# Audio tower layer: quantisation factors on GpSimd, heads turned back in a row, weights prepared in the attention block

### Which function is being tuned?

```python
def layernorm(x, g=1, b=0):    # over the last axis
    return (x - mean(x)) / sqrt(var(x) + 1e-5) * g + b
def act_quant(x):
    s = 127.0 / clip(max(abs(x), -1), 1e-5, None)
    return clip(round(x * s), -128, 127) / s
def weight_quant(w):
    s = 1.0 / clip(mean(abs(w)), 1e-5, None)
    return clip(round(w * s), -1, 1) / s
def bitlinear(x, w, b):
    xn = x * rsqrt(mean(x * x, -1) + 1e-5)
    return act_quant(xn) @ weight_quant(w).T + b

h = ((ewma(x) + ewma_reversed(x)) * 0.5) @ W.T + tok_b          # 375 x 256 per batch
n = layernorm(h)
q, k, v = bitlinear(n, wq, bq), bitlinear(n, wk, bk), bitlinear(n, wv, bv)  # 16 and 8 heads of 16
o = softmax(q @ k.T / 4) @ v
h = h + bitlinear(layernorm(o, ln_g, ln_b), wo, bo)
m = layernorm(h)
p = silu(act_quant(m) @ weight_quant(wg).T) * (act_quant(m) @ weight_quant(wu).T)   # 1024 wide
h = h + act_quant(p) @ weight_quant(wd).T
```

### What was edited?

Four things change together. The factors and scales of both attention quantisations move from VectorE to GpSimd, and the largest value of three tiles comes from one reduction. The head tiles `back0` to `back2` take slots 3 to 5, the token product is split into three uses, and several other uses and extras move. `prepare_weights` is gone: the small weights are made in iteration -3 of the attention stage, the large ones in iterations -2 and -1, in tiles that lie in rows of `resid` not yet used.

```diff
-    (4, "qkv0", PROJECT),
-    (5, "back1", OUTPUT),
-    (6, "qkv1", PROJECT),
-    (7, "qkv2", PROJECT),
-    (8, "back2", OUTPUT),
-    (9, "tok01", EMBED),
+    (4, "back1", OUTPUT),
+    (5, "back2", OUTPUT),
+    (6, "qkv0", PROJECT),
+    (7, "qkv1", PROJECT),
+    (8, "tok0", EMBED),
+    (9, "qkv2", PROJECT),
     (10, "kT", PROJECT),
-    (11, "tok2", EMBED),
     (12, "q0T", PROJECT),
-    (13, "q1T", PROJECT),
-    (16, "shift0", MAXIMA),
+    (13, "tok1", EMBED),
+    (14, "tok2", EMBED),
+    (16, "q1T", PROJECT),
+    (18, "shift0", MAXIMA),
...
# sync: order of the loads
+            sp.dma_start(qkv_f, qkv_t...).then_inc(small_loaded, 16)
+            sp.dma_start(wo_f, wo_t...).then_inc(small_loaded, 16)
# x of batch 0 follows, then tokw, vec, qk_bias
# tensor
+                if isinstance(it, int) and it == -EMBED:
+                    pe.wait_ge(small_sums, 4)
+                    nc.tensor.matmul(maxima_ps[:, 0, 0:4], ones, sums[:, 0:4], start=True, stop=True).then_inc(small_total, 1)
+                    pe.wait_ge(vectors_loaded, 48)
+                if isinstance(it, int) and it == -PROJECT:
+                    pe.wait_ge(big_sums, 3)
+                    nc.tensor.matmul(maxima_ps[:, 1, 0:3], ones, sums[:, 4:7], start=True, stop=True).then_inc(big_total, 1)
# scalar: extras
-                (2, 1): [(centre_heads, 0, OUTPUT), (square_heads, 0, OUTPUT), (centre_heads, 1, OUTPUT)],
-                (3, 1): [(copy_heads, 0, SCORES)],
-                (4, 0): [(square_heads, 1, OUTPUT)],
-                (4, 1): [(centre_heads, 2, OUTPUT), (square_heads, 2, OUTPUT)],
-                (6, 0): [(centre_tokens, 0, EMBED)],
-                (6, 1): [(copy_heads, 1, SCORES)],
-                (7, 0): [(centre_tokens, 1, EMBED), (centre_tokens, 2, EMBED)],
-                (8, 0): [(square_affine, 0, OUTPUT), (square_affine, 1, OUTPUT), (square_affine, 2, OUTPUT)],
-                (8, 1): [(square_tokens, 0, EMBED), (square_tokens, 1, EMBED), (square_tokens, 2, EMBED)],
+                (1, 0): [(centre_heads, 0, OUTPUT)],
+                (1, 1): [(centre_heads, 1, OUTPUT), (square_heads, 0, OUTPUT)],
+                (2, 1): [(centre_heads, 2, OUTPUT), (square_heads, 1, OUTPUT)],
+                (3, 1): [(square_heads, 2, OUTPUT), (copy_heads, 0, SCORES), (centre_tokens, 0, EMBED)],
+                (6, 0): [(square_tokens, 0, EMBED)],
+                (6, 1): [(copy_heads, 1, SCORES), (square_affine, 0, OUTPUT), (square_affine, 1, OUTPUT), (centre_tokens, 1, EMBED)],
+                (7, 0): [(centre_tokens, 2, EMBED), (square_affine, 2, OUTPUT), (square_tokens, 1, EMBED)],
+                (8, 1): [(square_tokens, 2, EMBED)],
# scalar: start
+                if isinstance(it, int) and it == -PROJECT:
+                    total_halves(WU, 0)
+                    total_halves(WD, 1)
...
+                if isinstance(it, int) and it == -MAXIMA:
+                    make_ternary(WG)
+                    make_ternary(WU)
+                    make_ternary(WD)
# vector
-            def largest(t, src, amax, inverse, done, b):
+            def largest(src, amax, inverse, done, b):
-                nc.vector.tensor_reduce(amax[:, t:t + 1], src[:, t, :], axis=AX.X, op=ALU.max,
+                nc.vector.tensor_reduce(amax[:, :], src[:, :, :], axis=AX.X, op=ALU.max,
...
-                (0, 1): [(scan, 0, EMBED)],
-                (1, 3): [(scan, 1, EMBED)],
-                (5, 0): [(scale_heads, 0, OUTPUT)],
-                (5, 3): [(scale_heads, 2, OUTPUT)],
-                (6, 0): [(scale_heads, 1, OUTPUT)],
-                (7, 1): [(largest_head, 0, OUTPUT), (largest_head, 1, OUTPUT)],
-                (7, 3): [(largest_head, 2, OUTPUT), (largest_token, 1, EMBED)],
-                (8, 0): [(largest_token, 0, EMBED)],
-                (8, 3): [(head_factors, 0, OUTPUT)],
-                (10, 0): [(largest_token, 2, EMBED)],
-                (10, 1): [(token_factors, 0, EMBED)],
+                (0, 0): [(scan, 0, EMBED)],
+                (2, 3): [(scan, 1, EMBED)],
+                (4, 1): [(scale_heads, 0, OUTPUT)],
+                (5, 1): [(scale_heads, 1, OUTPUT)],
+                (6, 1): [(scale_heads, 2, OUTPUT)],
+                (7, 2): [(largest_heads, 0, OUTPUT)],
+                (10, 0): [(largest_tokens, 0, EMBED)],
...
+                if isinstance(it, int) and it == -EMBED:
+                    total_small()
+                if isinstance(it, int) and it == -PROJECT:
+                    total_big()
+                    round_big()
...
+                    if isinstance(it, int) and it == -EMBED and n == 3:
+                        scale_small()
# gpsimd
+            def factors(small, amax, amax_ready, steps, step_count, scaled, b, first):
...
+                tt(gain, small[:, small.shape[1] - 6, :], half_power, ALU.pow).then_inc(steps, 1)
+                wait_alone(pool, steps, done(2), passed)
+                ts(limit, gain, MAX_FACTOR, 0.0, ALU.mult, ALU.add).then_inc(steps, 1)
+                tt(top, gain, amax[:, :], ALU.mult).then_inc(scaled, 1)
+                wait_alone(pool, steps, done(3), passed)
+                for t in range(TILES):
+                    last = ts(factor[:, t:t + 1], inverse[:, t:t + 1], 127.0, limit[:, t:t + 1], ALU.mult, ALU.min)
+                last.then_inc(scaled, 1)
```

More of the change, by code:

```diff
@@ L52 @@
 MAGIC = 12582912.0
+LATE = 60
 SPREAD = float(E)
@@ L125, in prepare_weights @@
         sb = lambda n, s, d: ctx.enter_context(nc.sbuf_tensor(n, s, d))
[L126 to L132, removed]
+        vec = lambda n: w.vec[:, VEC[n][0]:VEC[n][1]]
+        rows = lambda t0, n: resid[:, t0:t0 + n, :].rearrange("p t e -> p (t e)")
+        down_b = rows(LATE + 32, 4).bitcast(BF16).rearrange("p (j e) -> p j e", j=NJ)
+        gu_b = rows(LATE + 24, 8).bitcast(BF16).rearrange("p (h n) -> p h n", h=HALVES)
+        down_f = rows(LATE + 16, 8).rearrange("p (j e) -> p j e", j=NJ)
+        gu_f = rows(LATE, 16).rearrange("p (h n) -> p h n", h=HALVES)
+        qkv_f = rows(LATE - 4, 4).rearrange("p (h n) -> p h n", h=HALVES)
+        wo_f = rows(LATE - 6, 2).rearrange("p (h n) -> p h n", h=HALVES)
+        ones = rows(LATE - 7, 1)[:, 0:128]
         sums = sb("sums", [128, 7], FP32)
@@ L135, in prepare_weights @@
         inverse = sb("inverse", [128, 7], FP32)
-        ones = sb("ones", [128, 128], FP32)
-        loaded = [sem(f"w_loaded{i}") for i in range(4)]
+        source = {WQ: qkv_f[:, :, 0:E], WK: qkv_f[:, :, E:E + KV], WV: qkv_f[:, :, E + KV:E + 2 * KV], WO: wo_f[:, :, :],
+                  WG: gu_f[:, :, 0:INNER], WU: gu_f[:, :, INNER:2 * INNER], WD: down_f[:, :, :]}
+        ternary = {WQ: w.qkv[:, :, 0:E], WK: w.qkv[:, :, E:E + KV], WV: w.qkv[:, :, E + KV:E + 2 * KV], WO: w.wo[:, :, :],
+                   WG: gu_b[:, :, 0:INNER], WU: gu_b[:, :, INNER:2 * INNER], WD: down_b[:, :, :]}
@@ L138, in prepare_weights @@
+        size = {WQ: E * E, WK: E * KV, WV: E * KV, WO: E * E, WG: E * INNER, WU: E * INNER, WD: E * INNER}
+        SMALL, BIG = (WQ, WK, WV, WO), (WG, WU, WD)
         small_loaded = sem("w_small_loaded")
-        ones_set = sem("w_ones_set")
+        big_loaded = [sem(f"w_big_loaded{i}") for i in range(2)]
+        vectors_loaded = sem("w_vectors_loaded")
         ident_zero = sem("w_ident_zero")
         constants_set = sem("w_constants_set")
-        sums_ready = sem("w_sums_ready")
-        halves_ready = sem("w_halves_ready")
+        small_sums = sem("w_small_sums")
@@ L149, in prepare_weights @@
[L149 to L258, removed]
@@ L415, in iteration @@
                 s, m, c, d = it + SCORES, it + MAXIMA, it + PROJECT, it + EMBED
+                if isinstance(it, int) and it == 0:
+                    sp.wait_ge(big_saved, 32)
                 if live(it, EMBED):
@@ L460, in work @@
                 work_bank_free(name, it)
-                if name in ("tok01", "tok2"):
-                    if name == "tok01":
+                if name.startswith("tok"):
+                    t = int(name[3])
+                    if t == 0:
                         pe.wait_ge(average_ready, b + 1)
-                    for i, t in enumerate((0, 1) if name == "tok01" else (2,)):
-                        last = nc.tensor.matmul(work_ps[0:P, E * i:E * (i + 1)], average[:, tile_cols(t)], w.tokw[:, :],
-                                                start=True, stop=True)
+                    last = nc.tensor.matmul(work_ps[0:P, 0:E], average[:, tile_cols(t)], w.tokw[:, :], start=True, stop=True)
                 elif name in ("x0", "x1"):
@@ L689, in slot, with total_halves, make_ternary @@
                     empty(name, it)
-            def iteration(it, parity):
+            def total_halves(i, load):
+                act.wait_ge(big_loaded[load], 16)
+                for h in range(2):
+                    n = source[i].shape[1] // 2
+                    at = 2 * (i - WU) + h
```

(106 more changed lines are left out.)

133 lines of the change are left out of this document (70 added, 63 removed).

### What does the profiler show before the change?

How to read it: one execution, slowest core, us unless ns; L and a number is a source line. 1 busy time by engine, 2 the same in 40 slices (tenths; PEclk the granted TensorE clock), 3 DMA queues, 4 the chain that set the end, 5 groups by cost and what they waited for, 6 DMA issues and landing times. The chain is left out here.

```text
span 1850.8 us, 38440 instructions
## 1 busy us (share of the span) xinstructions
PE 1609.7 (87%) x10466; PEld 945.8 (51%) x10466; DVE 1471.8 (80%) x3622; ACT 1358.0 (73%) x2701; POOL 1086.1 (59%) x1742
## 2 busy tenths in 40 slices
PE   0489999999999999999999999999983989898987
PEld 0244455555455554454555445554432666666665
DVE  4378888888888888888888888888733778777875
ACT  3237877878877787877787887787673777777775
POOL 1335656666656656665666665665424676777774
PEclk9999999999999999999999999999895999999999
DMA  3223332333332333333333333233200001011011
GB/s 143 79 81 94 98 101 81 97 95 93 95 102 81 93 99 89 97 96 88 91 99 83 96 103 91 81 97 92 77 2 34 26 25 33 27 31 29 29 32 35
DMA packets 115014, 139.57 MB, mean 75 GB/s; under 512 B 8581, under 2 KB 101349, under 8 KB 114466
## 3 DMA queue, kind: packets, MB, share of 16 engines
q1 hardware_dynamic: 114978, 139.15, 26.8%
HBM read 68.81 MB, written 70.31 MB: 75 GB/s over the span
## 5 line engine op out<-in xcount | busy, mean ns | idle before, releaser
L717 DVE TENSOR_REDUCE maxima<-maxima_ps 125x1 f32<-125x375 f32 x1536 | 793.3, 541 | 113.8 <-PE maxima_ps L526 105.6
L592 ACT ACTIVATE probs<-scores_ps 125x750 f32<-125x750 f32 x768 | 590.0, 791 | 65.6 <-PE scores_ps L543 61.6
L526 PE MATMUL maxima_ps<-k_stack,q_stack 96*125 96x375 bf16 x1536 | 543.1, 360 | 78.3 <-DVE maxima L717 62.9
L526 PEld LDWEIGHTS maxima_ps<-k_stack,q_stack 96*125 96x125 bf16 x1536 | 209.3, 137 | 451.5 <-DVE maxima L717 340.0
L543 PE MATMUL scores_ps<-q_stack,k_stack 99*125 99x375 bf16 x1536 | 378.7, 328 | 2.1 <-ACT probs L592 1.8
L559 PE MATMUL heads_ps<-probs,values 125*32 125x375 f32 x3072 | 325.9, 496 | 0.0
L543 PEld LDWEIGHTS scores_ps<-q_stack,k_stack 99*125 99x125 bf16 x1536 | 211.1, 139 | 33.6 <-ACT probs L592 7.2
L1247 DVE SCALAR_TENSOR_TENSOR f_product<-gate_up_ps,f_gate_up_scale,f_silu 125x512 f32<-125x512 f32 x192 | 138.4, 748 | 83.3 <-ACT f_silu L1189 82.5
L1126 PE MATMUL gate_up_ps<-f_gu,f_x_ints_t 128*125 128x512 bf16 x768 | 184.7, 383 | 0.6 <-ACT f_x_ints_t L1208 0.6
L1317 POOL TENSOR_SCALAR f_product_ints<-f_product,f_product_small 125x1024 f32<-125x1024 f32 x96 | 107.6, 1121 | 81.9 <-DVE f_product_small L1264 81.9
L949 POOL TENSOR_TENSOR attn<-attn,w_vec 125x256 f32<-125x256 f32 x96 | 69.8, 728 | 112.5 <-ACT square_junk L638 112.4
(11 more groups left out here) (132 smaller groups left out, 2687.3 us busy)
## 6 DMA issues: line engine op xcount, KB each, us to landing
q_stack<-q_scratch SPq DMA_DIRECT2D x64, 562.5 KB, 4.7
q_scratch<-parts SPq DMA_DIRECT2D x64, 281.2 KB, 3.2
k_stack<-k_scratch SPq DMA_DIRECT2D x64, 281.2 KB, 5.2
q_scratch<-parts SPq DMA_DIRECT2D x64, 187.5 KB, 3.8
out<-f_result SPq DMA_DIRECT2D x32, 375.0 KB
k_scratch<-parts SPq DMA_DIRECT2D x32, 281.2 KB, 3.3
x_sb<-x SPq DMA_DIRECT2D x32, 187.5 KB, 4.7
k_scratch<-parts SPq DMA_DIRECT2D x32, 187.5 KB, 3.8
```

What stands on the lines that cost most here:

```text
L526: nc.tensor.matmul(maxima_ps[0:P, u % 2, 0:T], q_stack[parity][0:ROWS, head, tile_cols(t)], k_stack[parity][0:ROWS, head // 2, :], start=T ...
L592: nc.scalar.activation(probs[:, n % TILES, 2 * k:2 * k + 2, :], scores_ps[0:P, k, :, 0:T], ACT.Exp, scale=float(D) ** -0.5).then_inc(probs ...
L717: nc.vector.tensor_reduce(maxima[:, t, head:head + 1], maxima_ps[0:P, u % 2, 0:T], axis=AX.X, op=ALU.max)\
```

### How long did it take before?

| | before |
|---|---|
| time, median of 3 runs (lowest to highest) | 1851.7 us (1842.22 to 1851.89) |
| the profiled execution, its time and its span | 1852.62 us, 1850.8 us |
| TensorE matmul busy | 1609.7 us (87%) |
| VectorE busy | 1471.8 us (80%) |
| ScalarE busy | 1358.0 us (73%) |
| GpSimd busy | 1086.1 us (59%) |
| mean granted TensorE clock | 0.981 |

### What happened to the run time?

The kernel now needs 3.5% less time.

The changed kernel takes 1783.3 us (median of 4 runs, 1782.97 to 1784.97), the kernel before 1851.53 us. The ratio is 0.9645, 95% interval 0.9614 to 0.9676: 3.5% faster, 68 us, where 24 were predicted.

A forecast was written before the change was run, and what follows sets the result against it. The prediction took TensorE and VectorE to bind each other in the attention turns, so VectorE savings return only in part. From 1851.7 us it took 18 us for the turns and 6 us for the start: 1828 us, range 1795 to 1850.

The forecast's parts named there:

- a quarter to a third of it back, 0.6 us per turn, 18 us over some 30 turns: Attention turns: the share of VectorE's 2.2 us saving expected to shorten each turn, with TensorE at 37.2 us and its work unchanged.
- their 2.2 us of VectorE: VectorE's expected relief per attention turn: six small operations, the wait for GpSimd, and two joined reductions.
- 15 us free: GpSimd in an attention turn: it gains about 2 us of small operations and has 15 us free.
- 0.95 us of small operations: VectorE, per attention turn: six operations on 125x3 elements, about 0.15 us each, leave it.
- two times 0.25 us for the joined reductions: VectorE, twice per attention turn: one reduction of 768 elements estimated at 0.95 us, 0.25 us less than three of 256.
- The third part of the 2.2 us: VectorE, per attention turn: the 0.8 us its first factor operation stood waiting for GpSimd goes away.
- The start: Before the first batches: starting after the small weights, 6 us left of 20 us, as large weights precede batches two and three.
- the 18 us foreseen: Start of the kernel: the first batch starts after the small weights, near 18 us.
- The rival of the prediction: Attention turns: ScalarE's token-tile wait and head tiles sharing one bank stall 1.5 us per turn, about 1890 us; slower 0.11.
- The second part: Rival's head-tile half, attention turns: three turned-back tiles follow one another through one bank; both halves together 1.5 us per turn.

### Why was the prediction wrong: it put the gain on VectorE's work, and it came from the order?

The prediction forecast 1828 us (1795 to 1850) from 1851.7; the chip showed 1783.3. The direction was right, the size was not.

Taken in this order the parts add up: 58 us for the order of the work, 9 us for preparing the weights inside the attention stage, next to nothing for the factors moved to GpSimd and the joined reductions. They are not independent: from the order alone (1791.8 us), the weights moved and the reductions joined took off another 20 us (1771.9 us), and moving the factors to GpSimd then gave 11 us back.

**The main cause** is the new order of slots and extras. With that order alone in the kernel before (VectorE's factors, single reductions and the old weight block kept) the kernel took 1791.8 us, where the kernel before took 1850.1 on the same chip: 58 of the 68 us. Its turn, the time for one batch, was 38.38 us against 39.95, or against 39.77 in the turns that ran at full clock. VectorE was busy 35.16 us in it, before 35.05: not relieved at all. What shrank is waiting. Before, ScalarE's squares of the heads came late, GpSimd's small operations on them came late too, VectorE waited 0.79 us per turn for those, and TensorE waited 0.98 us in the same step for VectorE. With the order alone VectorE never waits for them, its idle time falls from 4.90 to 3.22 us per turn, and a maxima matmul waits 0.82 us per turn for VectorE (0.42 in the changed kernel) where it waited 1.80 before. TensorE's idle time fell from 2.69 to 1.73 us per turn, in both kernels. Its busy time fell by 0.6 us too, but that explains little: 0.2 us of it is the two turns at the lower clock before, and with the heads turned back in a row alone it fell as much (37.26 to 36.67 us) while the turn grew. The granted clock has a part in the 58 us: all 31 turns of the kernel with the order alone ran at full clock, five of the kernel before did not, which is worth some 10 us by the estimate at the end.

**The step that failed** is "a quarter to a third of it back, 0.6 us per turn, 18 us over some 30 turns". It took the moved factors for the source, weighed their 2.2 us of VectorE by a guess, and gave the moved slots no term of their own. Both halves were wrong.

- The work taken from VectorE (0.95 us of small operations, two times 0.25 us for the joined reductions) bought next to nothing: with order and relief, but the old weight block, the kernel took 1792.4 us, with the order alone 1791.8. The third part of the 2.2 us, VectorE's wait of 0.8 us for GpSimd, was real and did go, but the order removes it by itself. The joined reductions by themselves gave some 0.2 us per turn (38.15 us with them, factors on VectorE and the weights moved, against 38.38 with the order alone); the moved factors took it away. With everything changed but the factors left on VectorE, the kernel took 1771.9 us, 11 us less than with the change. With the factors moved and the reductions joined in the old order it took 1889.9 us, 41 us more than before; at full clock its turn was 0.93 us longer, some 29 us over 31 turns, and half of its turns ran at a lower clock. The prediction had priced GpSimd by its free time ("15 us free"). What counts is how late the result comes: from the last square to the quantised heads GpSimd takes 4.4 us (667.93 to 672.31 us in one trace) where GpSimd and VectorE together took 3.4 before. 0.86 us of it are the three factor operations, which were one of 0.16 us on VectorE; the power, 0.85 us, stood on GpSimd before as well. In the old order TensorE then waited 1.5 us in each turn for the heads. In the new order the squares stand earlier and the wait is 0.3 us; with them clustered again in step 8 the changed kernel took 1877.0 us, at a granted clock of 0.95.
- A lighter VectorE did not come out much lighter either: 0.36 us less busy per turn and not 1.45. The largest reason is that the records of its operations overlap. The durations of all of them add up to 39.87 us per turn before and 38.73 after, but 0.81 us of that difference was overlap, so the time in which VectorE does anything fell only by the rest. Besides, the backward scan took 1309 ns on average instead of 1147 and the scaling of the heads 855 instead of 823. The joined reduction took 944 ns, as estimated (0.95 us).
- The order is worth 1.39 us per turn at full clock, and it is a joint effect. The heads turned back in a row alone cost 0.71 us per turn, since VectorE's backward scan stood between the first and the second tile and held their bank; spreading the squares alone gave 0.20 us; heads, scans and squares together gave 1.09 us, and the rest of the order, with the token part, 0.30 us more. Only together do they bring GpSimd's operations behind the squares forward, from 28.4 us into the turn to 26.9. Putting the scans back in the changed kernel cost 0.89 us per turn, 25 us in total.

**The start** was sized too small, in the right direction: 6 us predicted, 9 us measured (the changed kernel with a weight block of its own took 1792.4 us). The first token product moved from 37.93 to 19.90 us, near the 18 us foreseen. The large weights then held up the second batch, as foreseen: its scan began at 39.92 us, behind them, which is only 7.7 us earlier than before. Another 6 us can be had at the start: with the factors on VectorE the first exponential comes at 100.9 us instead of 107.3. Why is open. GpSimd's longer chain is the obvious suspect, but with the weights in a block of their own, factors and joined reductions moved the first exponential only from 116.4 to 117.1 us.

**The rival of the prediction**, that ScalarE's wait for the first token tile and the three head tiles through one bank would make the kernel slower, named real waits, but small ones: ScalarE waited 0.5 us per turn for the token tile in the trace after (7.8 us over 16). The second part is what made the heads in a row lose when they were tried alone; the moved scan takes it away.

The Trainium skill, GPSIMD Engine Reference, section "Engine selection", advises VectorE for elementwise work and puts GpSimd at about half its speed for two inputs. On these small tiles the trace has 194 ns against 154 for the product of 125x3, a smaller gap; the larger loss is in the split factor (three operations of 301 ns against one of 162).

### What carries over to other kernels?

Where engines hand each other a bank many times per turn, their busy shares do not tell what a turn costs; split the turn by its steps, look at which wait ends last in each, follow it back through the engines, and price a reordering by those waits. Judge work moved to an idle engine by when its result is needed and how long its chain is, not by that engine's free time. And test the pieces of a reordering together as well as alone: here two pieces that gained 0.20 us and lost 0.71 us alone gained 1.09 us with the scans moved as well.

### What was not expected of the hardware?

The backward scan of VectorE (128x375) has no fixed price: its mean was 1147 ns in nine turns before, 1309 after, and, over turns 9 to 24, 1084 with the scans put back in the changed kernel and 1364 in the order without the token part, for the same operation on the same shape; the forward scan stayed at 998 to 1000 in all. GpSimd's addition to the values took 1633 ns before, under the backward scan, and 1011 after, where it ends before that scan begins:

```profile
842.34 1.01 POOL L879 TENSOR_TENSOR values<-values,w_vec 125x384 f32<-125x384 f32 x1
...
843.31 0.73 POOL L957 TENSOR_TENSOR attn<-attn,w_vec 125x256 f32<-125x256 f32 x1
843.44 1.39 DVE L676 TENSOR_TENSOR_SCAN backward<-w_decay,x_ends,x_sb 128x375 f32<-128x375 f32 x1
```

Each of the long cases overlaps an operation of the other engine. But overlap alone does not decide it: the forward scan overlaps GpSimd's work for 0.80 us per turn before and 0.82 after and stays at its 998 to 999 ns. The Trainium skill, SBUF — State Buffer, section "SBUF: two separate sides", describes the pair of ports that the two engines share as an exclusive lock, held for a whole instruction. No run here isolated it, and the forward scan shows that not every overlap costs time.

Three of the first 29 turns of the profiled execution before lasted 41.2 us instead of 39.6 to 39.9. The granted clock in their stretch was 0.96, some 3.2 us of 40 at the lower level (1.2 GHz); after, no turn but the first and the last ones strays from 38.3 or 38.4 us by more than 0.3 us. That is 4 us of the 68. The last two turns before, at 0.96 and 0.87, took 80.6 us together; with ScalarE's squares spread alone, at full clock, they took 73.7, and after 70.8. So the clock may account for some 10 of the 68 us, an estimate from these turns, and what set it down was not tried.
